# Router logits ahead of the row normalisers, exp and log in one early stretch, normalisers copied by VectorE

### Which function is being tuned?

```python
def ffn(X, routing_W, expert_bias, sW1, sb1, sW2, sb2, rW1, rb1, rW2, rb2):   # E = 8, K = 2
    shared = silu(X @ sW1 + sb1) @ sW2 + sb2
    logits = einsum('btd,ed->bte', X, routing_W) + expert_bias
    activation = sqrt(softplus(logits))
    top_vals, top_idx = top_k(activation, K)
    combine = sum(one_hot(top_idx, E) * top_vals[..., None], axis=-2)
    hdn = silu(einsum('nd,edh->enh', Xf, rW1) + rb1[:, None, :])
    y = einsum('enh,ehd->end', hdn, rW2) + rb2[:, None, :]
    return shared + einsum('ne,end->nd', cf, y)          # cf is combine, reshaped

x = x + tanh(g_xattn) * align(ctx, layernorm(x))         # dynamic time warping: costs, back walk, sum
x = x + tanh(g_ffn) * ffn(layernorm(x), ...)
```

### What was edited?

TensorE computes the logits (after both low parts of the tokens, `xl_r`) before it spreads the normalisers and before the low parts of the first two hidden tiles. ScalarE loads the exp/log table ahead of its wait for the end of the walk, computes exp and log before the first SiLU, and then loads the SiLU table; the two loads between the first and the second SiLU are gone. The copy of the normalisers out of PSUM moves from ScalarE to VectorE. VectorE takes the logits first, and the normalised tiles 0 to 3 come later among the router's operations: 2, 3 and 4 stand together ahead of the gates.

```diff
@@ ScalarE
+            nc.scalar.preload_act_table_set("natural_log_exp_and_others")
             act.wait_ge(prep_c, 3)
             act.wait_ge(span_r, 1)
...
-            act.wait_ge(rB_ps, 1)
-            nc.scalar.copy(rB, pRB).then_inc(rB_r, 1)
+            act.wait_ge(lg_r, 3)
+            nc.scalar.activation(ex[:, :, :], mag[:, :, :], ACT.Exp, scale=-1.0).then_inc(spa, 1)
+            act.wait_ge(spa, 1)
+            nc.scalar.activation(ln[:, :, :], ex[:, :, :], ACT.Ln, bias=1.0).then_inc(spa, 1)
+            nc.scalar.preload_act_table_set("silu_and_others")
             act.wait_ge(back_r, 1)
...
             silu(0)
             high_halves(0)
-            nc.scalar.preload_act_table_set("natural_log_exp_and_others")
-            act.wait_ge(lg_r, 3)
-            nc.scalar.activation(ex[:, :, :], mag[:, :, :], ACT.Exp, scale=-1.0).then_inc(spa, 1)
-            act.wait_ge(spa, 1)
-            nc.scalar.activation(ln[:, :, :], ex[:, :, :], ACT.Ln, bias=1.0).then_inc(spa, 1)
-            nc.scalar.preload_act_table_set("silu_and_others")
             silu(1)
@@ TensorE
             def logits():
                 pe.wait_ge(rwl_r, 1)
                 pe.wait_ge(rwF_r, 4)
+                pe.wait_ge(xl_r, KT)
...
             hidden(0, range(4))
             hidden(1, range(4))
+            logits()
             spread_normalisers()
             hidden(0, range(4, 6))
             hidden(1, range(4, 6))
-            logits()
             hidden(2)
@@ VectorE
-            normalised(0)
+            dve.wait_ge(rs2, 1)
             dve.wait_ge(lg_ps, 1)
...
-            normalised(1)
-            normalised(2)
+            dve.wait_ge(rB_ps, 1)
+            nc.vector.tensor_copy(rB, pRB).then_inc(rB_r, 1)
+            normalised(0)
             dve.wait_ge(spa, 1)
...
-            normalised(3)
+            normalised(1)
             dve.wait_ge(sort_r, B)
...
             link(nc.vector.tensor_tensor(oh2[:, :, :], oh2[:, :, :], oh[:, :, :], ALU.subtract))
+            normalised(2)
+            normalised(3)
             normalised(4)
             dve.wait_ge(pw, 1)
```

### Where does the old version spend its time?

One profiled execution on the slowest core, in us unless ns is written; L12 is line 12 of the kernel. 1 busy time (PEld: TensorE's weight loads), 2 busy tenths in 40 slices (PEclk: granted clock), 3 DMA queues, 4 the chain that ended last, 5 costly groups with the idle time before them and its releaser, 6 DMA issues.

```text
span 113.4 us, 2178 instructions; the slowest of 8 cores (113.1 to 113.9 us)
## 1 busy us (share of the span) xinstructions
PE 83.0 (73%) x574; PEld 59.4 (52%) x574; DVE 93.8 (83%) x577; ACT 64.8 (57%) x125; POOL 39.2 (35%) x74
## 2 busy tenths in 40 slices
PE   3958913049779979495279899689998279999940
PEld 3647903029635554254177898565554145647720
DVE  5699750699999999999999888795639999978990
ACT  0827586950922464999991000145699995896300
POOL 7586018500048400023100695003045446052700
PEclk9999985555785999999955569999999958999996
DMA  2959616785000000000000000000000000000015
GB/s 55 256 137 300 110 25 78 38 229 180 3 3 0 3 0 3 0 6 0 0 10 3 0 0 6 0 0 0 0 0 6 0 3 0 0 0 0 0 50 136
DMA packets 9199, 4.64 MB, mean 41 GB/s; under 512 B 4090, under 2 KB 9156, under 8 KB 9188
## 3 DMA queue, kind: packets, MB, share of 16 engines
q1 hardware_dynamic: 7700, 3.53, 13.4%
q10 hardware_dynamic: 1392, 0.85, 2.7%
q0 software_dynamic: 96, 0.14, 1.0%
HBM read 3.70 MB, written 0.79 MB: 40 GB/s over the span
## 4 chain that ended last, share of the span: by engine, by line
DVE 44%; PE 26%; DMA 11%; ACT 9%; issue 3%; POOL 2%; SPq 1%; DVEq 1%; POOLq 0%; ACTq 0%
DVE arena L1174 9%; DVE arena L1185 8%; PE bank L1020 8%; PE bank L969 6%; DMA Dall<-lane_rows 5%; DVE arena L1182 5%; DVE DF L1156 4%; DVE LF L1161 4%; DMA xt<-x 3%; PE bank L739 3%; DMA lane_rows<-dist 2%; POOL Dall L397 2%; PE bank L926 2%; ACT Dall L703 2%; DVE xt L1385 2%
## 5 line engine op out<-in xcount | busy, mean ns | idle before, releaser
L1182 DVE TENSOR_TENSOR_SCAN arena<-arena,Dall 128x33 f32<-128x33 f32 x70 | 15.4, 219 | 5.3 <-DMA Dall<-lane_rows 5.3
L864 PE MATMUL bank<-DF,gather 128*128 128x128 f16 x64 | 10.4, 229 | 10.0 <-DVE LF L1161 10.0
L1020 PE MATMUL bank<-w,Dall 128*128 128x256 f16 x108 | 14.5, 281 | 3.3 <-POOL Dall L397 2.4
L397 POOL TENSOR_TENSOR Dall<-turned,Dall 128x512 f16<-128x512 f32 x9 | 10.4, 1156 | 15.5 <-ACT turned L706 15.5
L969 PE MATMUL bank<-xT,w 128*128 128x512 f16 x54 | 13.8, 400 | 0.3 <-ACT xT L505 0.3
L1174 DVE TENSOR_TENSOR arena<-arena 128x32 f32<-128x32 f32 x70 | 14.0, 199 | 0.0
L1020 PEld LDWEIGHTS bank<-w,Dall 128*128 128x128 f16 x108 | 10.0, 100 | 7.4 <-POOL Dall L397 3.5
L739 PE MATMUL bank<-ident,ones 128*128 128x128 f32 x60 | 12.3, 360 | 2.1 <-POOL ones L357 1.8
L864 PEld LDWEIGHTS bank<-DF,gather 128*128 128x128 f16 x64 | 6.6, 104 | 13.8 <-DVE DF L1156 12.5
L1385 DVE SCALAR_TENSOR_TENSOR xt<-bank,gout,xt 128x256 f32<-128x256 f32 x32 | 13.0, 477 | 0.1
L739 PEld LDWEIGHTS bank<-ident,ones 128*128 128x128 f32 x60 | 11.2, 266 | 2.9 <-POOL ones L357 1.8
(11 more groups left out here) (264 smaller groups left out, 203.2 us busy)
## 6 DMA issues: line engine op xcount, KB each, us to landing
w1f<-L_ffn_rW SPq DMA_DIRECT2D x2, 512.0 KB, 7.5
w2f<-L_ffn_rW SPq DMA_DIRECT2D x1, 1024.0 KB, 7.3
xt<-x SPq DMA_DIRECT2D x4, 128.0 KB, 4.2
ct<-ctx ACTq DMA_DIRECT2D x4, 128.0 KB, 4.4
out<-xt SPq DMA_DIRECT2D x2, 128.0 KB, 2.5
out<-xt ACTq DMA_DIRECT2D x2, 128.0 KB, 2.6
lane_rows<-dist SPq DMA_DIRECT2D x3, 64.0 KB, 2.1
w1f<-L_ffn_sW SPq DMA_DIRECT2D x1, 128.0 KB, 5.8
```

What stands on the lines that cost most here:

```text
L397: return nc.gpsimd.tensor_tensor(o, whole, high, ALU.subtract)
L864: mm = nc.tensor.matmul(pFlags[:, :, W * q:W * q + W], gather[:, kind, q, lanes_of], flags[:, rows, :], start=(n == 2 and kind == 0), stop ...
L1020: mm = nc.tensor.matmul(pY[s][k], halves[:, s % 3, a, S * k:S * k + S], w2[:, b, expert[s], :], start=(k % 2 == 0 and (a, b) == (0, 0)), s ...
L1182: nc.vector.tensor_tensor_scan(R[:, t + 1, :], M[:, t, :], Dall[:, t, :], BIG, ALU.min, ALU.add).then_inc(costs, 1)
```

### What were the times without the change?

| | us |
|---|---|
| median of 3 runs | 116.87 (115.88 to 116.87) |
| profiled execution: its time | 116.26 |
| profiled execution: spans of the 8 cores | 113.1 to 113.9 |
| VectorE (DVE) busy, of 113.4 | 93.8 |
| TensorE (PE) busy | 83.0 |
| ScalarE (ACT) busy | 64.8 |
| GpSimd (POOL) busy | 39.2 |

### Did it help?

Run time went down by 1.1%.

The kernel takes 114.98 us, median of four runs (114.74 to 116.48), against 116.66 us before, measured beside it (115.88 to 116.87). The ratio is 0.9893 with a 95% interval of 0.9847 to 0.9939: faster by 0.6 to 1.5%. The forecast of 115.3 us, in a range of 114.2 to 116.7 us, holds the time. The profiled execution took 115.09 us; its cores span 110.3 to 112.2 us (before 113.1 to 113.9). The run of 116.48 us was a slow one, with one die at a lower clock, and is left out of the ratio.

A forecast was written before the change was run, and what follows sets the result against it. VectorE, nearly never idle from the gates on, was taken to bound the end: 2.3 us of waits freed, less 0.65 copy and 0.3 stalls, leave about 1.4 us off 116.87, taken as high; forecast 115.3 us, range 114.2 to 116.7.

The forecast's parts named there:

- Where the gain would be read: From the gates to the end: VectorE has nearly no idle time, and TensorE's waits are mostly for VectorE's sums.
- The waits: VectorE before the first normalised tile and the softplus correction: 3.65 us become about 1.35 (0.95 logits, 0.4 normalisers).
- Freed waits taken as gain: On VectorE ahead of the gates: the shortened waits were counted as 2.3 us that come free.
- The copy charged at 0.65 us: VectorE gains a 128x512 copy, at most 0.69 us, charged at 0.65 us against the freed waits.
- Stretched operations, charged at 0.3 us net: GpSimd's subtraction stall on VectorE may go, but the first subtraction now meets the one-hot operations: 0.3 us net cost.
- The sum: On VectorE: 2.3 us freed, less 0.65 for the copy and 0.3 for stalls, about 1.4 us gained.
- The way to the other side: Second-layer product 0.7 us later, two GpSimd stalls (1.7 us), tiles ahead of gates: near 117.5 us; slower by over 1%, 0.07.

### Why was the prediction right, and the step in it that was wrong?

**The outcome and its cause.** The change makes the kernel 1.1% faster (ratio 0.9893, 0.9847 to 0.9939). On every core the gates (`gout`) come about 1.67 us earlier, counted from the tokens' variances (11.57 to 11.59 instead of 13.25 to 13.28 us), and the stretch from the gates to the end is as long as it was (20.25 and 20.31 us). The main cause is a pair that must go together: exp and log run before the first SiLU, so that VectorE no longer waits for them, and the early logits keep that SiLU, and through GpSimd the root of the sorted softplus, from slipping behind. Neither half pays alone. With exp and log moved alone the kernel took 116.68 against 116.3 us (ratio 1.0015, 0.9973 to 1.0057), the gates at 13.25 us as before; with the rest of the change and exp and log in their old place it was slower (ratio 1.0098, 1.0057 to 1.0138), the gates at 14.46 us.

**Where the gain would be read: right.** The prediction held that VectorE is nearly always busy from the gates to the end and that the gain is what its waits before the gates give up. The end moved by 1.72 us, the gates by 1.67.

**The waits: right.** It put VectorE's two waits, before the first normalised tile and before the softplus correction, 3.65 us together, at 1.35 us after the change. They are 1.00 and 0.22 us. Exp was expected near 80.5 us; on a core whose variances come at the same time as on the profiled core of before it is at 80.45. The first normalised tile was expected 0.9 us later, and is 0.86 us later.

**Freed waits taken as gain: the wrong step.** The sum went from VectorE's waits straight to the gates. Moving exp and log alone removed VectorE's wait for exp and started the softplus correction 1.86 us earlier, and nothing came of it: ScalarE's first SiLU slipped behind the table load, GpSimd's first subtraction of low halves behind the SiLU, and the root, which stands behind that subtraction in GpSimd's program, was done at 11.72 instead of 10.82 us. VectorE waited 0.87 us for it and lost the rest to two operations that GpSimd's subtractions stretched (1.03 and 1.14 us in place of 0.19 and 0.18, where before one had lost 0.87). With only the root put ahead of that subtraction, the same kernel took 114.75 us (ratio 0.9832), the gates at 12.22 us, 1.03 us earlier; on five of its cores another 0.95 us went behind the gates, by stretches that happened to fall away. The prediction did not name this path at all; its number came out because, with the logits first, the root is done 0.5 us before VectorE gets to it, and for the prediction that was luck. How near that is: two more table loads, 2.57 us, ahead of the first SiLU moved the root by 2.57 us and the gates by 2.57 us, though VectorE's own inputs up to the sorting were untouched.

**The copy charged at 0.65 us: right in length, wrong as a cost.** It takes 0.69 us of VectorE, but it lies where VectorE would otherwise wait for the same copy on ScalarE. With the copy back on ScalarE, VectorE waited 1.10 us and started the first normalised tile 0.1 us behind that copy's end, 4.22 us after the variances and not 4.14; the table load and the first SiLU began 0.47 us later, and so did the gates. Of these 0.47 us, 0.38 are a 128x32 operation held for 1.18 us and not 0.80, since GpSimd's first subtraction ended later; the root was not waited for. The copy on VectorE is a part of the gain.

**Stretched operations, charged at 0.3 us net: near.** Before, one 128x32 operation took 1.05 us where its neighbour of the same shape took 0.18: 0.87 us lost. After, two take 0.80 and 0.67 us where such operations otherwise take 0.19 and 0.18: 1.10 us lost, 0.23 net. The Trainium skill, GPSIMD Engine Reference, Key points, says that GpSimd shares its SBUF interfaces with VectorE and contends with instructions that have two SBUF inputs or run in a 2-port mode; the trace agrees, as the operations stretched read only SBUF and end when GpSimd's subtraction ends (86.48 and 86.52 us in the first case), while with the tiles in their old order a normalised tile, which reads PSUM, started within 0.01 us of the subtraction and took 0.67 us.

**The sum.** 3.65 - 1.22 of waits, less 0.69 for the copy and 0.23 of stretch, is 1.51 us; the gates moved by 1.67. The 0.16 us between lie in VectorE's work and not in its gaps: from the variances to the gates it is idle for 1.81 us instead of 4.21, and busy for 9.78 instead of 9.04, 0.74 more where copy and stretch make 0.92. Three normalised tiles one behind the other take 1.89 us there, where three apart take 0.67 to 0.69 us each. The forecast had 1.4 us, and set its time another 0.2 us lower because it took the 116.87 us before for high; the kernel before, measured again beside the other, had 116.66 us.

**The way to the other side.** It rested on the second-layer product coming 0.7 us later, on stalls, and on three normalised tiles standing ahead of the gates. The product came 0.81 us later (8.55 instead of 7.74 us) and cost nothing, since the gated sums wait for the gates. The tiles cost nothing either: in their old order the gates came at 11.59 us. What could have turned the change is the first SiLU's path to the gates, by the root above all.

**What stays open.** How the 1.67 us divide between the logits' new place on TensorE alone and the copy is only bounded: the copy is worth 0.47 us with the logits first, and the other 1.20 us (gates at 13.25 us with exp and log moved alone, 12.05 with the logits first too and the copy on ScalarE) belong to the logits' new place together with the new order of the tiles; the logits first without exp and log early, copy on ScalarE, wasn't run.

### What carries over to other kernels?

When a wait is removed from an engine that seems to set the pace, list every input of the next operation that the end hangs on, and follow each one through the engines' program order: here a tiny operation stood behind a subtraction on GpSimd that hung on the very work that the move delayed. A table load moved into an idle stretch cost nothing here, but the load back must then stand somewhere; see what waits behind it. Moving a copy to the busiest engine can pay where that engine would wait for it anyway.

### What did the runs show of the hardware that was not expected?

- Which VectorE operations GpSimd's subtraction stretches is a matter of a tenth of a microsecond in phase: one that started 0.01 us ahead of a subtraction took its 0.19 us, one that started 0.02 us behind it took 1.18. This moves the end by up to 0.95 us, over half of what the change brings. In the kernel with exp and log early and the root first, the casts behind the gates fell between two subtractions, and the gates-to-end stretch was 19.36 to 19.38 us on five cores instead of 20.31. Single-input operations are stretched too: `gout` (one SBUF tensor and a per-partition factor) took 1.02 instead of 0.24 us with exp and log moved alone, a cast 1.09 instead of about 0.20 after the change. The root, 1.65 us on GpSimd, stretched none of the operations beside it (0.18 to 0.19 us each before the change).
- A table load costs 1.28 us and no more here: in the run with two more loads the three follow each other at 1.29 to 1.30 us, and the first SiLU starts 0.02 us behind the last. The Trainium skill, ScalarE: Activation LUTs, What ACT_TABLE_LOAD costs, states about 1283 ns for the load, with which the trace agrees, and about 1380 ns of drain at every switch. By that, as an estimate, the two loads would have cost 5.3 us. They cost 2.57, so the measurement decides against the drain here.
- In the masks' stretch some cores fell to half clock: the windows of 73 to 76 us show a granted clock of 0.50 and 0.56 on two cores after (1.00 on the others, and on all cores of the profiled execution before), that is the lower level, 1.2 GHz. On these cores the stretch from VectorE's copy of `span`, behind the walk, up to the variances takes 5.20 and 5.22 us instead of 3.88. The kernels with exp and log alone, with exp and log put back, with two more loads and with the old tile order had one or two such cores, the other two had none. In the 3 us before, TensorE was busy for 1.55 us on a core that fell and for 1.54 us on one that did not. No edit here is tied to it, but it is 1.3 us on what may be the slowest core, most of what the change brings.
- In the kernel with the root first, three cores took 20.64 to 20.87 us from the gates to the end instead of 19.36. The windows of two cores (columns: stretch, busy time and count of TensorE, weight loads, VectorE, ScalarE and GpSimd, then the granted clock), first the one of 19.37 us, then the one of 20.87:

```profile
86.00:90.00 4.00, 2.82 (x21) 1.98 (x22) 3.76 (x9) 3.94 (x7) 2.24 (x2) 1.00 0.01 4
...
86.00:90.00 4.00, 2.77 (x14) 1.82 (x15) 3.76 (x9) 3.94 (x7) 2.28 (x2) 0.74 0.02 4
```

  TensorE had waited 2.31 us before its first second-layer product on both cores; on one the clock then fell. The low clock itself cost 0.56 us: VectorE had to wait for a hidden tile. The other 0.94 us of the 1.50 are a cast that by this delay met GpSimd's subtraction, 1.14 us in place of 0.20:

```profile
91.71 0.69 DVE L1324 TENSOR_TENSOR arena<-bank,Dall 128x512 f32<-128x512 f32 x1 [0.48 <-PE bank L969]
...
92.78 1.14 DVE L1393 CAST cf<-res 128x64 bf16<-128x64 f32 x1
```

  This is not peculiar to a kernel whose VectorE no longer waits. With exp and log put back, where VectorE waits 3.85 us for exp, one core fell to 0.73 and 0.50 in the windows of 90 to 94 and 94 to 98 us and took 21.63 us from the gates to the end; another, at 0.57 in the first window and 1.00 in the second, took the usual 20.24. What decides whether a low clock is paid for was not tested.
